# A graph network kernel: the bases' load placed behind the stores of x1, and the last coefficient subtraction behind the row statistics

**Trace summary.** The page is one execution under the profiler, slowest core; times in us unless marked ns, Lnnn a source line. Parts: engine busy times, 40 slices in busy tenths (PEclk is TensorE's granted clock), DMA queues, the critical chain, the costliest instruction groups (busy, mean ns, idle before and its releaser), DMA issues.

```text
span 1148.3 us, 23479 instructions
## 1 busy us (share of the span) xinstructions
PE 1043.0 (91%) x9505; PEld 691.3 (60%) x9508; DVE 817.7 (71%) x1702; ACT 445.0 (39%) x1027; POOL 509.9 (44%) x542
## 2 busy tenths in 40 slices
PE   1678889889999999995489999999999999999997
PEld 1566556555644564465366666676666666666665
DVE  4689899887546556887566776876876776776753
ACT  1588889887300040025233332332332332332320
POOL 5043000000067400000377777776776766766761
PEclk9777899889999999997589999999999999999999
DMA  6163000000111010100422222222212212212210
GB/s 162 43 186 90 1 1 1 1 1 1 56 22 27 9 56 1 48 9 15 130 55 54 59 54 59 58 52 54 59 49 56 58 50 54 59 49 54 58 49 24
DMA packets 48801, 55.34 MB, mean 48 GB/s; under 512 B 15543, under 2 KB 39129, under 8 KB 48182
## 3 DMA queue, kind: packets, MB, share of 16 engines
q0 software_dynamic: 16240, 31.95, 11.2%
q1 hardware_dynamic: 32454, 21.87, 6.6%
HBM read 42.10 MB, written 8.49 MB: 44 GB/s over the span
## 4 chain that ended last, share of the span: by engine, by line
PE 72%; DVE 13%; issue 5%; SPq 3%; DMA 2%; POOL 2%; ACT 2%; DVEq 1%; ACTq 0%
PE ps L1679 21%; PE ps L1532 20%; PE ps L1658 15%; PE ps L1673 10%; DVE arena L1108 8%; PE ps L1521 2%; SPq L681 2%; POOL arena L838 2%; PE ps L1686 1%; PE ps L1692 1%; PE ps L1479 1%; SPq L738 1%; DMA dinv_col<-dinv_scratch 1%; DVE arena L1262 1%; PE ps L1509 1%
## 5 line engine op out<-in xcount | busy, mean ns | idle before, releaser
L838 POOL DMA_INDIRECT arena<-x_scratch,arena x437 | 412.9, 945 | 195.2 <-issue 124.2
L1532 PE MATMUL ps<-arena,u 125*128 125x480 fp8e5 (+1 forms) x1575 | 363.0, 357 | 1.2 <-ACT arena L892 1.2
L973 ACT COPY arena<-ps 125x400 f32<-125x400 f32 x364 | 169.6, 524 | 390.0 <-PE ps L1673 367.5
L1679 PE MATMUL ps<-arena,u 125*128 125x448 f32 x650 | 296.0, 539 | 0.0
L1658 PE MATMUL ps<-hT,arena 128*128 128x192 f32 x874 | 226.5, 352 | 13.1 <-DMA arena<-x_scratch,arena 13.0
L1532 PEld LDWEIGHTS ps<-arena,u 125*128 125x128 bf16 x1575 | 153.5, 98 | 107.9 <-ACT arena L892 1.7
L1658 PEld LDWEIGHTS ps<-hT,arena 128*128 128x128 f32 x874 | 148.8, 192 | 97.1 <-issue 67.7
L1108 DVE TENSOR_TENSOR arena<-arena 128x2048 bf16<-128x2048 bf16 (+2 forms) x158 | 188.9, 1253 | 18.5 <-PE ps L1521 15.5
L1521 PE MATMUL ps<-arena 128*128 128x125 bf16 x1256 | 151.9, 236 | 32.4 <-DVE arena L1108 30.7
L1673 PEld LDWEIGHTS ps<-dinv_all,u 64*128 64x128 bf16 x4368 | 108.4, 96 | 107.4 <-issue 92.2
L1323 DVE TENSOR_TENSOR u<-ps,arena 128x512 bf16<-128x512 bf16 x182 | 76.5, 420 | 122.7 <-PE ps L1673 114.0
(11 more groups left out here) (187 smaller groups left out, 717.1 us busy)
## 6 DMA issues: line engine op xcount, KB each, us to landing
arena<-x_scratch,arena POOLq DMA_INDIRECT x437
arena<-hT SPq DMA_DIRECT2D x2, 1562.5 KB, 7.1
edge_scratch<-arena SPq DMA_DIRECT2D x5, 403.0 KB, 5.5
arena<-in_x_dram SPq DMA_DIRECT2D x1, 1562.5 KB
dinv_all<-dinv_scratch SPq DMA_DIRECT2D x1, 1562.5 KB, 8.5
h_scratch<-hT SPq DMA_DIRECT2D x1, 1562.5 KB, 6.9
first_term_scratch<-arena SPq DMA_DIRECT2D x1, 1562.5 KB
arena<-first_term_scratch SPq DMA_DIRECT2D x1, 1562.5 KB
```

What stands on the lines that cost most here:

```text
L838: nc.gpsimd.indirect_dma_start(out=gat[:, j, :], out_offset=None, in_=x1_d, in_offset=bass.IndirectOffsetOnAxis(ap=idxg[:, j:j + 1], axis= ...
L973: nc.scalar.copy(o, ps[0:BLK, octet_bank(k, w), 0:4 * ND].rearrange("p (i m) -> p m i", i=4)).then_inc(s_se, 1)
L1532: return T.matmul(ps[:, agg_bank(l, c), 0:CW[c]], u[0:BLK, s, k, :], region[:, s, 0:CW[c]], start=(first and s == 0 and k == 0), stop=(end ...
L1679: last = T.matmul(ps[:, 5, 0:NB * DN].rearrange("p (b n) -> p b n", b=NB), xb[0:BLK, s, :], sD[half][0:BLK].rearrange("p (b v) n -> p b v ...
```

**Starting point.**

- median of 3 runs: 1145.95 us (1143.07 to 1146.01)
- profiled execution, its own time: 1150.11 us
- profiled execution, span: 1148.3 us
- TensorE matmul busy: 1043.0 us (91%)
- VectorE busy: 817.7 us (71%)
- ScalarE busy: 445.0 us (39%)
- GpSimd busy: 509.9 us (44%)
- mean granted TensorE clock: 0.949 of full speed
- chain of waits that ended last: PE 72%, DVE 13%, issue 5%, SPq 3%, DMA 2%, POOL 2%, ACT 2%

**Computes.**

```python
# L0: three graph convolutions, all four states through one linear layer
for l in range(3):
    hw = h @ W[l].T
    h = elu(segment_sum(hw[src] * norm, dst) + b[l]) + h
x1 = layernorm(x + concat(h_list) @ lin_w.T + lin_b)      # x1: 3125 x 128

# L1: a relational layer over the same edges, 8 relations from 4 bases
W = einsum('rb,bio->rio', w_comp, bases)
msg = x1[src] * edge_weight[:, None]
agg = segment_sum(msg, edge_type * N + dst)               # 8 x 3125 x 128
out = layernorm(x1 + einsum('rni,rio->no', agg, W))
```

**Modification.** The load of the bases, with its wait for the statistics of all seven batches (`s_var` at `NUB`), stood ahead of the stores of x1 in SyncE's program. It now stands behind them, without that wait; each store still waits for its own batch (`s_x1`). On VectorE the subtraction that makes the third coefficient part, with its wait for the second part (`s_cq` at 4), stood ahead of the statistics loop and now stands behind it.

```diff
@@ SyncE @@
             sp.wait_ge(s_agg, A0 + 4)
             sp.wait_ge(s_yd, 16)
             sp.dma_start(yt[0:BLK], y_d.rearrange("(s p) d -> p s d", p=BLK)).then_inc(s_back[4], 16)
-            sp.wait_ge(s_var, NUB)
-            sp.dma_start(basesS[:, :, :], bases.rearrange("b i o -> i b o")).then_inc(s_bas, 16)
 
             for j in range(NUB):
                 b0, b1 = blocks_of(j)[0], blocks_of(j)[-1] + 1
                 sp.wait_ge(s_x1, j + 1)
                 sp.dma_start(x1_d[b0 * BLK:b1 * BLK, :].rearrange("(s p) d -> p s d", p=BLK), xb[0:BLK, b0:b1, :]).then_inc(s_x1d, 16)
+            sp.dma_start(basesS[:, :, :], bases.rearrange("b i o -> i b o")).then_inc(s_bas, 16)
@@ VectorE @@
                     V.tensor_tensor(coefT, coefT, coefP[:, :, 0:NB, :], ALU.subtract).then_inc(s_cr, 1)
-            dve.wait_ge(s_cq, 4)
-            V.tensor_tensor(coefP[:, :, 2 * NB:3 * NB, :], coefT, coefP[:, :, NB:2 * NB, :], ALU.subtract).then_inc(s_cp, 1)
 
             for t in range(NUB + 1):
                 if t < NUB:
...
                     V.scalar_tensor_tensor(shift[0:BLK, b0:b0 + nb], mv[0:BLK, b0:b0 + nb, 0], -1.0, rstd[0:BLK, b0:b0 + nb],
                                            ALU.mult, ALU.mult).then_inc(s_shift, 1)
+            dve.wait_ge(s_cq, 4)
+            V.tensor_tensor(coefP[:, :, 2 * NB:3 * NB, :], coefT, coefP[:, :, NB:2 * NB, :], ALU.subtract).then_inc(s_cp, 1)
             dve.wait_ge(s_back[0], 32)
```

**Effect.** Faster: a run takes 1.3% less time than it did.

| | before | after |
|---|---|---|
| median | 1145.89 us (4 runs) | 1130.01 us (4 runs, 1128.02 to 1132.72) |
| profiled execution, its own time | 1150.11 us | 1132.72 us |
| profiled execution, span | 1148.3 us | 1130.9 us |

The kernel became 15.9 us faster by the medians. The ratio is 0.9869 with a 95% interval of 0.9847 to 0.9892, which is 12 to 18 us. The busy time hardly changed (TensorE 1038.8 us instead of 1043.0, VectorE 819.2 instead of 817.7): what went is waiting.

A forecast was written before the change was run, and what follows sets the result against it. The prediction took the last store of x1, then the octets, to bound the start of the gather stage; first tile 11.9 us earlier plus some shorter gather waits made 13.3 us off 1145.95, so 1132.6 us, range 1129.0 to 1137.0.

The forecast's parts named there:

- The rival by which moving VectorE's 3.36 us gives nothing: VectorE behind the statistics loop: the moved 3.36 us come back there, octets and end move 2 us or less, 1144 us or more.
- the one by which early stores are of no use without early statistics: SyncE's stores of x1: issuing them early helps only once the statistics are early too; alone, a gain under 3 us.
- The wait, not the load: SyncE's queue: stores no longer wait for all statistics, so the first five are issued as their batches become ready.
- Gathers 12 to 15 us earlier: Last store to GpSimd: seventh store issued near 542 instead of 553.8, landing 3 to 6 us, gathers starting at 545 to 548.
- Octets 2.0 us earlier: Behind the statistics loop: VectorE pays the 3.36 us there, so indices and octets move only from 545.49 to 543.5 us.
- the lesser bound: TensorE's first tile: starts once six octets are through, near 557.4 us rather than 569.26, which is 11.9 us earlier.
- 3.1 us of later waits for gathers: TensorE behind its first tile: about 3.1 us of waits in this chunk can shrink too, bounding the gain at 15 us.
- The strongest way to a slower kernel: Ahead of the octets: longer idling keeps the clock low some 34 us longer, costing 17 us, near 1150; slower had chance 0.02.
- The bases: SyncE's load issued behind the stores: it lands near 548 us, before the bases are wanted.

**Why the prediction was right, and where its terms were off.**

**The main cause.** The forecast was 1132.6 us, in a range of 1129.0 to 1137.0, and 1130.01 us was measured. The gathers of the last stage start when the last of seven stores of x1 has landed, and TensorE stood idle for gathered rows for 9.91 us. The stores waited for the statistics of all seven batches, a wait that belonged to the bases' load ahead of them in SyncE's program, and then took 14.16 us in one row. With the change each store goes off when its batch is ready. The time from the last batch's readiness (544.59 us before, 537.21 after) to the first gather (560.06 and 542.91) fell from 15.5 to 5.7 us, and the last batch itself was ready 5.3 us earlier because the subtraction and the idle time ahead of it left the head of the statistics. That is 9.8 and 5.3 us, 15.1 together, and the kernel gained 15.9 us by the medians (1145.89 to 1130.01), 15.3 us in the traces, counted from a common instruction ahead of the change.

**The two halves.** With only the stores freed the first gather came 9.8 us earlier, and the kernel took 1132.97 us against 1146.42 (by the interval 9 to 15 us less, by the trace 10.4); with only the subtraction moved it came 5.3 us earlier, and the kernel took 1139.69 us against 1146.42 (4 to 8 us less, by the trace 3.5). The rival by which moving VectorE's 3.36 us gives nothing fell with the second, the one by which early stores are of no use without early statistics with the first.

**The wait, not the load.** The prediction gave the gain to the missing wait. With the load behind the stores but the wait kept ahead of them, the gathers came 8.5 us later than with the whole change, and the kernel took 1139.52 us. The load itself had cost 1.3 us.

**Gathers 12 to 15 us earlier: right, at its upper edge (15.1 us).** The prediction let the fifth and sixth store occupy the queue 2.3 us each, as in the old row, so that the seventh came near 542 us on the old profile's clock. The seventh was issued 0.02 us after its batch was ready. The first six stores, 1.7 to 3.2 us apart, occupied the queue about 0.25 us each. The 2.3 us were the pace of a row of stores close behind each other, not the price of one. The landing, 5.42 us for a last store of only 62.5 KB, was within the 3 to 6 us that the prediction allowed.

**Octets 2.0 us earlier: mis-sized, they came 4.6 us earlier.** Octets are the coefficient products that TensorE makes before it takes gathered rows. The prediction charged the moved subtraction's 3.36 us in full behind the loop and left the 2.44 us idle time between the loop and the next operation as it was. In that place the program has no VectorE arithmetic, only waits, the read of the flag and the entry of the branch. In the kernel after, that idle time is gone: the first operation of the branch starts at 538.86 us, with the subtraction just ending. The cost was 0.9 us instead of 3.36. With the subtraction put back ahead of the loop the idle time was there again, but 1.23 us long, and the whole change was then 3.4 us ahead at the octets and not 4.6: 1.2 us of the 4.6 hang on the one profile of the kernel before. No run here shows what decides between the two lengths.

**From the octets to the end: the sum rested on the lesser bound.** The prediction let the octets set the first tile, 11.9 us earlier, and of 3.1 us of later waits for gathers it counted 1.4 us, which makes 13.3. The first tile came 14.1 us earlier and the end 15.3. The larger shift of the octets is not what made the difference. With the subtraction done twice behind the loop the octets came 1.2 us earlier than before, less than was forecast, and the first tile 10.8 us, but the first dense product behind the tiles came 14.4 us earlier and the end 14.7. The gathers, 15.1 us earlier, set the end nearly alone, and what TensorE lost at its first tile came back in shorter waits, 3.6 us of it in that run. So the 3.1 us were no bound, and the 15 us added up from them held for the end only to within 0.3 us, by luck.

**Are the octets the limit now?** No. TensorE does enter its first tile straight from the octets, but with a second subtraction behind the loop the first tile came 3.4 us later and the end at most 1.0 us. In all fourteen profiles, whatever the kernel, the first dense product came 32.8 to 34.2 us behind the first gather, and 31.2 to 44.6 us behind the first octet. GpSimd, with a gather each 1.25 us, sets the stage, and the way to a faster kernel leads through the last store. With the bias addition one block earlier, where VectorE idled, and with statistics issued without a wait between them, the gathers came 4.8 us earlier, the end 3.1 to 3.7 us, and the kernel took 1126.22 us, with the kernel after at 1130.98 on the same chip.

**The clock.** The strongest way to a slower kernel was that a longer idle stretch ahead of the octets would hold the clock at its lower level of 1.2 GHz for another 34 us, as long as it lay there before (541 to 575 us). The idle stretch grew from 12.49 to 14.57 us, and in both kernels the clock fell within it, but after the change it stood at half for 27 us only (530 to 557 us). In both it rose again once TensorE was in its tiles, which it entered at 569.26 us before and at 553.06 after. The clock has no visible part in the gain: from the first gather to the first dense product it took 33.2 us before and 33.0 after. Rows before, then after, of the busy time in 555 to 565 and 565 to 575 us (columns: length, busy us of PE, PEld, DVE, ACT, POOL; granted clock, DMA share, GB/s):

```profile
555.00:565.00 10.00, 3.00 (x64) 2.50 (x59) 6.74 (x17) 2.71 (x6) 3.82 (x4) 0.50 0.53 152
565.00:575.00 10.00, 5.74 (x57) 4.71 (x58) 2.09 (x5) 0.91 (x2) 7.55 (x8) 0.51 0.54 127
```

```profile
555.00:565.00 10.00, 9.99 (x169) 8.09 (x168) 8.73 (x22) 4.63 (x10) 7.56 (x9) 0.89 0.21 54
565.00:575.00 10.00, 7.62 (x71) 5.26 (x71) 7.18 (x19) 2.69 (x6) 7.56 (x9) 0.66 0.22 55
```

The dip to 0.66 follows TensorE's wait of 1.81 us for a gather at 566.85.

**The bases.** Behind the stores their load was issued at 539.08 us and took 4.4 us to land, some 7 us before TensorE needed them. This point held.

**What stays open.** With only the subtraction moved the gathers gained 5.3 us, but the first dense product 4.4 and the end 3.5. With the statistics in a row the gathers gained 4.2 us against the kernel after, the end about 2.2. TensorE's waits for gathers do not tell why: 13.8 us in the first against 13.0 before, and 5.7 in the second, where four profiles of the kernel after have 2.4 to 5.6. GpSimd waited longer for TensorE to free its buffers, 30.8 and 31.0 us in all against 27.7 before and 26.2 to 28.9 after. What lies behind that was not tried.

**What to carry to other kernels.**

A wait in an in-order queue holds all that stands behind it: put a load that nobody wants yet behind the stores that the next stage waits for, and let each store wait for its own data alone. Work that must be done but that nobody on the critical path needs yet belongs into a time in which its engine would idle; the stretch in which VectorE reads the flag and enters the branch hid 2.4 of 3.4 us here, against the one profile before, and 1.2 us against another. Before handing VectorE's work to an idle GpSimd, ask what VectorE does at that moment: the bias addition of 3.49 us, moved off it, made one VectorE operation take 6.7 us longer.

**What the runs showed of the hardware.**

- GpSimd arithmetic held up the VectorE operations with two SBUF inputs and none of the others that ran beside it: an addition of two SBUF tensors on VectorE took 7.39 us instead of 0.66 beside a GpSimd addition of 6.94 us, and one on four columns took 2.10 us instead of 0.16 beside one of 6.07 us, during which statistics, aggregations and an addition out of PSUM kept their times.
- Row statistics over 128 columns, four in a row, took 0.87 us without waits between them and 1.28 us with a wait behind each; three aggregations took 0.31 us and a fourth behind a wait 0.18, where four with waits took 0.83.
- A store of 250 KB occupied the queue 0.25 us when the one ahead of it was 1.7 us or more away, and about 2.2 us in a row of stores. One of 62.5 KB, issued 0.39 us behind another store, occupied it 1.81 us and landed 5.42 us after its issue.
- Before the change was reached, the kernels came to the same instruction at anything from 482.60 to 489.27 us, while in the kernel after everything from there to the end of the middle stage repeated within 0.1 us (first gather 55.69 to 55.75 us later in four profiles). Distances from a common instruction told apart what medians with intervals of 2 to 3 us could not.
